# Features of a linear attention: queries without stacking, keys in 64-row halves

## The chip, the cores and the metric

One core of a Trainium2 chip runs the whole program. The metric is device time in microseconds of one execution, the median of the runs.

## The reference

Eight images of 256 channels and 32 x 32 points go through three layers. Layer 0 normalises groups of channels, takes queries, keys and values for eight heads of 32 channels, and does softmax attention over the 1024 points of an image, with a projection and a residual. Layer 1 is a linear attention; layer 2 routes tokens to eight experts. The change touches layer 1:

```python
q = to_heads(q) * scale
k = to_heads(k)
v = to_heads(v)
q_prime = jnp.exp(jnp.einsum('bhnd,fd->bhnf', q, proj))
k_prime = jnp.exp(jnp.einsum('bhnd,fd->bhnf', k, proj))
k_sum = k_prime.sum(axis=2)
D = jnp.einsum('bhnf,bhf->bhn', q_prime, k_sum)
D_inv = 1.0 / (D + 1e-06)
context = jnp.einsum('bhmf,bhmd->bhfd', k_prime, v)
out = jnp.einsum('bhnf,bhfd->bhnd', q_prime, context) * D_inv[..., None]
```

Every head has 32 channels and 128 features; `proj` is the same for all heads.

## The kernel before

The program has two parts. `images` takes the eight images one after the other, both attention layers for each; `routing` does the experts when all are done. Within `images` every engine has its own instruction stream, written out by hand in the order in which it is to run, and semaphores tie the streams together. Each engine's `back(it, ahead)` does one image from the layer 0 scores to the end of layer 1, and where `ahead` is true (seven of the eight images) it also does the first steps of the next image in between: its normalisation, its layer 0 projections (`front_tile`, `front_v`, `front_end`) and its rounding.

Products that need more than one pass's precision are split. A value is kept as `hi`, rounded, and `lo`, what is left of it, and a product is the sum of three: high by high, low by high, high by low. ScalarE writes `hi` out of PSUM, VectorE writes `lo` from PSUM and `hi`.

Layer 1 in one image goes like this on TensorE:

- The normalised tokens are turned to channels in two halves of 512 tokens (`norm_to_channels`, L534). ScalarE and VectorE take them as `xn_hi` and `xn_lo`.
- `project_tile` (L378) makes the four tiles `k0, k1, q0, q1` (128 channels, four heads each) for the first half of the tokens. After the second half is normalised, `project_v` (L386) makes V for the first token pairs, then the four tiles follow for the second half, and the last two V products.
- `key_features(tt)` (L615), for a block of 128 tokens: for each group of four heads three products, tokens x 128 channels by 128 channels x 512. The right operand (`pk_hi`, `pk_lo`) holds the projection four times, on the diagonal blocks, and zeros elsewhere. ScalarE takes the exponential of the 1024 features (L850) into a ring in `probs`, VectorE sums them over the blocks in `f_sum` (L1203, L1206).
- `context(tt)` (L623) multiplies the features with V, in column tiles of 32, one for each head of a group. Features of block `tt + 2` follow context `tt`.
- `query_features(n)` (L648), for head and half `n`: one product of 96 rows by 512 tokens. Its 96 rows are the three products of the split, stacked: SP copies `hi`, `hi` and `lo` of each head's 32 channels under each other into `q_st` by 24 DMAs (`stack`, L337), and `pst_q` holds the projection in the same way. ScalarE takes the exponential (L872). Between the queries stand the next image's layer 0 tiles, and `attend(u)` (L658), which multiplies query features with the context.
- Layer 0 uses the same buffer `q_st` for its queries, and `k_st` for its keys. SP is one queue in order: two query tiles of layer 1, the first tile of the next image, a wait until all query features are done (the buffer is free then), the other three tiles, then the image's stores. GpSimd sends the row of maxima into `q_st` (L304) ahead of the next image's scores (L478).

PSUM has eight banks, and each wait for a copy out of a bank stands in the code as a semaphore.

```python
if n >= 2:
    pe.wait_ge(qf_done, it * 2 * H + n - 1)
pe.matmul(ps[:, n % 2, :], pst_q[:, :], q_st[0:STACK, G * g + j, half * HALF:half * HALF + HALF],
          start=True, stop=True).then_inc(qf_mm, 1)
```

Of the kernel before, what the change touches and what calls it, by code (L numbers as in the profile page):

```python
# [27 lines left out]
P = 128  # L28
# [7 lines left out]
NF = 128  # L36
E = 8
# [31 lines left out]
WO_BANKS = 4, 6, 5, 7  # L69

# [38 lines left out]
def images(nc, x, consts, gn_w, gn_b, w0, b0_qk, b0_v, wp, bp, w1, wo, bo, proj4, gate_w, t3, ln2, gates):  # L109
    with ExitStack() as ctx:  # L110
# [26 lines left out]
        pst_q = sb("pst_q", [STACK, NF], F32R)  # L137
# [26 lines left out]
        pj_hi, pj_lo = (t_tok[:, i, 0:NF].bitcast(F32R) for i in (1, 2))  # L164
# [51 lines left out]
        stacked = [[sem(f"stacked{la}{j}") for j in range(2 * HG)] for la in range(2)]  # L216
# [37 lines left out]
        q_stack_free = sem("q_stack_free")  # L254
# [62 lines left out]
        def _(sp):  # L317
# [11 lines left out]
            def stack(it, layer, j):  # L329

                kind, g = TILES[layer][j]
                dst, src = (k_st, (hi, lo, hi)) if kind == "k" else (q_st, (hi, hi, lo))

                sp.wait_ge(qk_split[layer], it * 8 + 4 + j + 1 if layer else it * 8 + 2 * j + 2)
                for i in range(G):
                    for r in range(3):
                        sp.dma_start(dst[D * r:D * r + D, G * g + i, :].bitcast(F32),  # L337
                                     src[r][D * i:D * i + D, j, :].bitcast(F32)).then_inc(stacked[layer][j], 16)

            def front(ia):  # L340
                for j in range(2 * HG):
                    stack(ia, 0, j)
# [24 lines left out]
        def _(pe):  # L367
# [83 lines left out]
            def row_maxima(it):  # L451

                for n in range(H * TT):
                    h, qt = divmod(n, TT)
                    if n % (G * TT) == 0:
                        for j in range(n // (G * TT) * 2, n // (G * TT) * 2 + 2):
                            pe.wait_ge(stacked[0][j], it * TILE_DMAS + TILE_DMAS)
# [10 lines left out]
            def score(it, n):  # L468
# [4 lines left out]
                if half == 0 and n % SLOTS == 0:  # L473
                    for j in (2 * g, 2 * g + 1):
                        pe.wait_ge(stacked[0][j], it * TILE_DMAS + TILE_DMAS)
# [68 lines left out]
            def back(it, ahead):  # L544
# [58 lines left out]
                pe.wait_ge(qk_split[1], it * 8 + 4)  # L603
                project_v(1, 4, 2)
# [1016 lines left out]
```

## Time and profile before

| what | value |
|---|---|
| median of 3 runs | 1733.91 us (1728.39 to 1735.35) |
| the profiled execution, its own time | 1733.32 us |
| its span in the profile | 1731.6 us |
| busy: TensorE, VectorE, ScalarE | 1430.5, 1193.7, 930.7 us |
| mean granted clock of TensorE | 0.909 of full |

TensorE's rows are matmuls (PE) and weight loads (PEld). Matmuls overlap, so the distance from one row's start to the next row's start says what a matmul takes of the engine, and the length of a row says when its result is there. A row that merges several instructions gives their count. The idle time in front of a row and the work that ended it stand in brackets.

### The profile page before, as it was taken

What the parts mean: (1) busy time and instruction counts of PE and PEld (TensorE: products, weight loads), DVE (VectorE), ACT (ScalarE), POOL (GpSimd) and SP (SyncE); (2) the same over time, 40 slices, a digit from 0 to 9 for tenths busy, and PEclk for the clock granted to TensorE, in tenths of its full rate; (3) what the DMA queues carried; (4) which work ended last, traced back from release to release, by engine and by line L of the source; (5) the groups of instructions that cost most, each with busy time, mean ns of one, the idle gap of its engine ahead of it and who ended that gap; (6) DMA issues with size and microseconds to landing.
All of it is one profiled execution on the core that took longest, in us unless ns stands there. A gap on an engine that the chain in (4) does not pass through costs nothing. (4 is left out here: it accounts for less than half of the span.)

```text
span 1731.6 us, 25454 instructions
## 1 busy us (share of the span) xinstructions
PE 1430.5 (83%) x8772; PEld 807.5 (47%) x8772; DVE 1193.7 (69%) x1970; ACT 930.7 (54%) x1234; POOL 60.0 (3%) x61
## 2 busy tenths in 40 slices
PE   4898999899989898989999998989899988411145
PEld 3336643565346533753366336643565355211124
DVE  4697669856995598657976697669756973577612
ACT  3673658466855585557646774668366844100002
POOL 1000000000000000000000000000000000000330
PEclk9899999999999999999999999999999998655557
DMA  5402450047004600371035302450047003300339
GB/s 139 117 1 62 104 155 2 26 109 186 1 25 103 170 24 25 74 165 58 2 97 119 104 1 70 103 148 1 29 106 185 1 1 74 114 0 0 132 55 359
DMA packets 62255, 140.54 MB, mean 81 GB/s; under 512 B 12816, under 2 KB 33040, under 8 KB 62096
## 3 DMA queue, kind: packets, MB, share of 16 engines
q1 hardware_dynamic: 52624, 106.88, 24.6%
q0 software_dynamic: 9472, 31.72, 5.7%
q8 instruction: 77, 1.26, 0.3%
q14 instruction: 82, 0.67, 0.1%
HBM read 35.80 MB, written 27.00 MB: 36 GB/s over the span
## 5 line engine op out<-in xcount | busy, mean ns | idle before, releaser
L799 ACT ACTIVATE probs<-ps 128x1024 f32<-128x1024 f32 x512 | 490.5, 1035 | 100.3 <-PE ps L478 88.6
L1138 DVE TENSOR_TENSOR dacc<-dacc,probs 128x1024 f32<-128x1024 f32 x320 | 368.7, 1218 | 0.6 <-ACT probs L799 0.6
L478 PE MATMUL ps<-q_st,k_st 97*128 97x512 f32 x1024 | 325.1, 440 | 21.5 <-DMA q_st<-probs 16.3
L478 PEld LDWEIGHTS ps<-q_st,k_st 97*128 97x128 f32 x1024 | 178.4, 195 | 256.3 <-ACT probs L799 182.0
L510 PE MATMUL ps<-probs,v_sb 128*32 128x512 f32 x2048 | 276.7, 612 | 0.0
L1107 DVE RECIPROCAL rec<-ps 128x512 f32<-128x512 f32 x32 | 107.4, 3358 | 54.3 <-PE ps L492 54.3
L1457 ACT ACTIVATE t_out<-rps 128x512 f32<-128x512 f32 x16 | 8.9, 595 | 219.5 <-PE rps L1445 194.5
L1135 DVE TENSOR_TENSOR dacc<-probs 128x1024 f32<-128x1024 f32 x64 | 73.8, 1195 | 40.7 <-ACT probs L799 28.9
L850 ACT ACTIVATE probs<-ps 128x1024 f32<-128x1024 f32 x64 | 65.6, 1025 | 59.1 <-PE ps L615 59.1
L510 PEld LDWEIGHTS ps<-probs,v_sb 128*32 128x32 f32 x2048 | 44.4, 109 | 102.9 <-issue 78.0
L378 PE MATMUL ps<-xn_hi,w_hi 128*128 128x512 f32 x256 | 82.6, 404 | 8.8 <-DVE xn_lo L1050 8.3
L752 ACT ACTIVATE v_sb<-ps 128x512 f32<-128x512 f32 x64 | 37.2, 592 | 96.8 <-PE ps L386 96.8
L516 PE MATMUL ps<-h_sb,wp_sb 128*128 128x512 f32 x128 | 68.1, 670 | 18.5 <-DVE h_sb L1114 18.5
L872 ACT ACTIVATE probs<-ps 128x512 f32<-128x512 f32 x128 | 69.0, 595 | 23.7 <-PE ps L648 23.5
L1206 DVE TENSOR_TENSOR dacc<-dacc,probs 128x1024 f32<-128x1024 f32 x48 | 58.7, 1223 | 31.4 <-ACT probs L850 31.4
L378 PE MATMUL ps<-xn_hi,w_lo 128*128 128x512 f32 x256 | 80.1, 394 | 0.0
L378 PE MATMUL ps<-xn_lo,w_hi 128*128 128x512 f32 x256 | 79.5, 392 | 0.0
L985 DVE SCALAR_TENSOR_TENSOR lo<-ps,b_sb,hi 128x512 fp32r<-128x512 f32 x64 | 47.8, 747 | 40.5 <-ACT hi L741 40.5
L1172 DVE TENSOR_TENSOR lo<-ps,hi 128x512 fp32r<-128x512 f32 x64 | 42.7, 688 | 40.6 <-ACT hi L823 40.6
L386 PE MATMUL ps<-w_hi,xn_hi 128*128 128x256 f32 x256 | 57.1, 306 | 15.9 <-DVE xn_lo L1166 15.9
L658 PE MATMUL ps<-probs 128*32 128x512 f32 x512 | 65.9, 635 | 4.2 <-ACT probs L872 4.2
L615 PE MATMUL ps<-pk_hi,hi 128*128 128x512 f32 x128 | 56.5, 441 | 5.9 <-issue 5.1
(212 smaller groups left out, 2092.3 us busy)
## 6 DMA issues: line engine op xcount, KB each, us to landing
q_st<-hi SPq DMA_DIRECT2D x256, 128.0 KB, 2.4
k_st<-hi SPq DMA_DIRECT2D x128, 128.0 KB, 2.3
q_st<-lo SPq DMA_DIRECT2D x128, 128.0 KB, 2.4
probs<-in_x POOLq DMA_DIRECT2D x8, 1024.0 KB, 5.4
k_st<-lo SPq DMA_DIRECT2D x64, 128.0 KB, 2.3
t_sb<-in_x POOLq DMA_DIRECT2D x8, 1024.0 KB, 5.2
t_rows<-t_tok SPq DMA_DIRECT2D x8, 1024.0 KB, 6.0
ln_rows<-t_sb SPq DMA_DIRECT2D x8, 1024.0 KB, 7.1
```

Source lines behind the costliest of these rows:

```text
L378: mm = pe.matmul(ps[:, bank, :], a[:, kc, j * P:j * P + P], b[:, kc, half * HALF:half * HALF + HALF], start=i == 0, stop=i == 3 * KC - 1)
L478: mm = pe.matmul(ps[:, 2 * (n % BANKS) + i, :], k_st[0:STACK + 1, h, kt * P:kt * P + P], q_st[0:STACK + 1, h, half * HALF:half * HALF + HA ...
L510: mm = pe.matmul(ps[D * j:D * j + D, 6, :], v_sb[:, kt, D * h:D * h + D], exponentials(j), start=kt == 0, stop=kt == TT - 1, tile_position ...
L516: mm = pe.matmul(ps[:, bank, :], wp_sb[:, kc, o * P:o * P + P], h_sb[:, kc, half * HALF:half * HALF + HALF], start=kc == 0, stop=kc == KC - 1)
L658: mm = pe.matmul(ps[D * j:D * j + D, bank + u % 2, :], ctx_t[:, k, D * j:D * j + D], probs[:, Q_SLOT + n // 2 % Q_RING, n % 2 * HALF:n % 2 ...
L799: act.activation(probs[:, n % RING, :], two_banks(2 * (n % BANKS)), ACT.Exp, scale=QK_SCALE).then_inc(exp_done, 1)
L850: act.activation(probs[:, tt % RING, :], two_banks(2 * (tt % 2)), ACT.Exp).then_inc(kf_done, 1)
L872: act.activation(probs[:, Q_SLOT + n // 2 % Q_RING, n % 2 * HALF:n % 2 * HALF + HALF], ps[:, n % 2, :], ACT.Exp, scale=PERF_SCALE).then_in ...
L1107: main.add(dve.reciprocal(rec[:], ps[:, 7, :]))
L1135: ins = dve.tensor_tensor(acc, probs[:, (n - 2) % RING, :], probs[:, n % RING, :], ALU.add)
L1138: ins = dve.tensor_tensor(acc, acc, probs[:, n % RING, :], ALU.add)
L1206: ins = dve.tensor_tensor(f_sum, f_sum, probs[:, tt % RING, :], ALU.add)
```

## The change

Four things change.

- Query features read `hi` and `lo` in place, in 32-row tiles. For a pair of heads, whose channels lie in neighbouring quarters of the rows, the three products of the split go out by turns, head after head, into two PSUM banks. A pair waits until both banks are copied out, where a single head waited for its own.
- Key features take the heads in pairs of 64 rows: for each group of four heads the three products have two matmuls of 256 columns, one for each pair, into different banks. The features of a head lie elsewhere in the ring, which `feature_at` gives.
- Layer 1's stacks fall away, and with them the semaphores and SP's wait for the query features. SP stacks the next image's four tiles one after the other.
- In the second half of the tokens the first two V products stand ahead of the wait for the normalised tokens, in banks 2 and 3, and the tiles come in the order q0, q1, k0, k1, in banks 6, 7, 4 and 5.

```diff
+PAIRS = 2
+ROWS = P // PAIRS
+SECOND_HALF = (2, 6), (3, 7), (0, 4), (1, 5)
+def feature_at(h):
+
+    g, pair, i = h // G, h % G // 2, h % 2
+    return (pair * HG * 2 + g * 2 + i) * NF
...
             def back(it, ahead):
-                for j in (2, 3):
-                    stack(it, 1, j)
                 if ahead:
-                    stack(it + 1, 0, 0)
-
-                    sp.wait_ge(qf_mm, it * 2 * H + 2 * H)
-                    sp.sem_inc(q_stack_free, 1)
-                    for j in (1, 2, 3):
-                        stack(it + 1, 0, j)
+                    front(it + 1)
...
                 pe.wait_ge(t_tok_done, it * 4 + 4)
+                for pair in (0, 1):
+                    project_v(1, 2 + pair, pair)
                 pe.wait_ge(xn_act, it * 4 + 4)
                 pe.wait_ge(xn_dve, it * 4 + 4)
-                for pair in (0, 1):
-                    project_v(1, pair, pair)
-                for j, bank in enumerate((2, 3, 6, 7)):
-                    if j >= 2:
-                        pe.wait_ge(qk_split[1], it * 8 + j - 1)
+                for n, (j, bank) in enumerate(SECOND_HALF):
+                    pe.wait_ge(qk_split[1], it * 8 + n + 1)
                     project_tile(1, bank, j, 1)
-                    if ahead and j == 1:
-                        pe.wait_ge(v_done[1], it * 4 + 2)
+                    if ahead and n == 1:
                         group_means(it + 1)
-                pe.wait_ge(qk_split[1], it * 8 + 4)
-                project_v(1, 4, 2)
+                project_v(1, 0, 2)
                 if ahead:
                     group_variances(it + 1)
-                project_v(1, 5, 3)
+                pe.wait_ge(v_done[1], it * 4 + 1)
+                project_v(1, 2, 3)
...
                     for g in range(HG):
                         for i, (left, right) in enumerate(((hi, pk_hi), (lo, pk_hi), (hi, pk_lo))):
-                            mm = pe.matmul(ps[:, 2 * (tt % 2) + g, :], left[:, g, tt * P:tt * P + P], right[:, :],
-                                           start=i == 0, stop=i == 2)
+                            for pair in range(PAIRS):
+                                rows = slice(ROWS * pair, ROWS * pair + ROWS)
+                                mm = pe.matmul(ps[:, 2 * (tt % 2) + pair, 2 * NF * g:2 * NF * g + 2 * NF],
+                                               left[rows, g, tt * P:tt * P + P],
+                                               right[rows, 2 * NF * pair:2 * NF * pair + 2 * NF],
+                                               start=i == 0, stop=i == 2)
                     mm.then_inc(kf_mm, 1)
...
-                for j in (2, 3):
-                    pe.wait_ge(stacked[1][j], it * TILE_DMAS + TILE_DMAS)
...
                     if n >= 2:
-                        pe.wait_ge(qf_done, it * 2 * H + n - 1)
-                    pe.matmul(ps[:, n % 2, :], pst_q[:, :], q_st[0:STACK, G * g + j, half * HALF:half * HALF + HALF],
-                              start=True, stop=True).then_inc(qf_mm, 1)
+                        pe.wait_ge(qf_done, it * 2 * H + n - 1 + 1)
+                    for i, (left, right) in enumerate(((pj_hi, hi), (pj_lo, hi), (pj_hi, lo))):
+                        for m in (n, n + 1):
+                            rows = slice(D * (m % G), D * (m % G) + D)
+                            mm = pe.matmul(ps[:, m % 2, :], left[rows, :],
+                                           right[rows, HG + g, half * HALF:half * HALF + HALF],
+                                           start=i == 0, stop=i == 2)
+                    mm.then_inc(qf_mm, 2)
...
-                for r, part in enumerate((pj_hi, pj_lo, pj_hi)):
-                    rows = slice(D * r, D * r + D)
-                    dve.tensor_copy(pst_q[rows, :], part[rows, :].bitcast(F32))
```

ScalarE's and VectorE's loops over the second half follow the same table, and the features' readers use `feature_at`. The line numbers of the changed kernel lie one to three behind those of before in this part.

Three places show the instructions themselves. The first is TensorE behind the second `norm_to_channels` (L534 before, L535 now), where the V products (L386, L387) begin; before:

```order
L534 MATMUL ps<-cst,dacc 128x128 [waits ln1_done]
L534 MATMUL ps<-cst,dacc 128x128 x7
L386 MATMUL ps<-w_hi,xn_hi 128x256 [waits xn_dve,xn_act,t_tok_done]
L386 MATMUL ps<-w_hi,xn_hi 128x256
L386 MATMUL ps<-w_lo,xn_hi 128x256 x2
L386 MATMUL ps<-w_hi,xn_lo 128x256 x2
```

And now:

```order
L535 MATMUL ps<-cst,dacc 128x128 [waits ln1_done]
L535 MATMUL ps<-cst,dacc 128x128 x7
L387 MATMUL ps<-w_hi,xn_hi 128x256 [waits t_tok_done]
L387 MATMUL ps<-w_hi,xn_hi 128x256
L387 MATMUL ps<-w_lo,xn_hi 128x256 x2
L387 MATMUL ps<-w_hi,xn_lo 128x256 x2
```

The waits for `xn_act` and `xn_dve` stand now 12 rows further on, on the first `project_tile` of the second half.

The second place is TensorE in the key features, one block (L615 before, L616 now) behind a context block (L623, L626); before:

```order
L623 MATMUL ps<-probs,v_sb 32x128 x7
L615 MATMUL ps<-pk_hi,hi 128x512 [waits kf_done]
L615 MATMUL ps<-pk_hi,lo 128x512
L615 MATMUL ps<-pk_lo,hi 128x512
L615 MATMUL ps<-pk_hi,hi 128x512
```

And now:

```order
L626 MATMUL ps<-probs,v_sb 32x128 x7
L616 MATMUL ps<-pk_hi,hi 128x256 [waits kf_done]
L616 MATMUL ps<-pk_hi,hi 128x256
L616 MATMUL ps<-pk_hi,lo 128x256 x2
L616 MATMUL ps<-pk_lo,hi 128x256 x2
```

Each product of 512 columns has become two of 256, one after the other, twelve in a block where there were six.

The third place is TensorE in the queries (L648 before, L650 now), between an attend block (L658, L662) and the next image's tile (L378, L379); before:

```order
L658 MATMUL ps<-probs 32x512 x7
L648 MATMUL ps<-q_st,pst_q 128x512 [waits qf_done] x2
L378 MATMUL ps<-xn_hi,w_hi 128x512 [waits qk0_split]
L378 MATMUL ps<-xn_hi,w_hi 128x512
L378 MATMUL ps<-xn_hi,w_lo 128x512 x2
```

And now:

```order
L662 MATMUL ps<-probs 32x512 x7
L650 MATMUL ps<-hi,pj_hi 128x512 [waits qf_done]
L650 MATMUL ps<-hi,pj_hi 128x512
L650 MATMUL ps<-hi,pj_lo 128x512 x2
L650 MATMUL ps<-lo,pj_hi 128x512 x2
L379 MATMUL ps<-xn_hi,w_hi 128x512 [waits qk0_split]
```

Two matmuls, each with its own wait, have become six with one wait ahead of all.

## Rows read from the trace of the kernel before

**Rows 1.** Busy time by stretch: PE, PEld, DVE, ACT, POOL; clock, DMA share, GB/s.

```profile
529.00:547.00 18.00, 17.23 (x177) 11.50 (x177) 11.56 (x12) 10.23 (x11) 0.00 (x0) 1.00 0.65 147
...
587.00:601.00 14.00, 9.42 (x52) 5.97 (x54) 2.56 (x10) 8.77 (x13) 0.56 (x1) 0.77 0.96 254
```

**Rows 2.** Groups of instructions, the first V product: busy, mean ns, idle before, releaser.

```profile
L386 PE MATMUL ps<-w_hi,xn_hi 128*128 128x256 f32 x256 | 57.1, 306 | 15.9 <-DVE xn_lo L1166 15.9
```

**Rows 3.** Timeline of TensorE, V products and the first key features: start us, us.

```profile
516.67 0.40 PE L386 MATMUL ps<-w_lo,xn_hi 128*128 128x256 f32 x2
516.91 0.40 PE L386 MATMUL ps<-w_hi,xn_lo 128*128 128x256 f32 x2
...
529.23 0.47 PE L615 MATMUL ps<-pk_hi,hi 128*128 128x512 f32 x1 [0.73 <-issue]
```

**Rows 4.** Timeline of TensorE, key features and context, and the stage's end.

```profile
532.20 0.65 PE L623 MATMUL ps<-probs,v_sb 128*32 128x128 f32 x16
532.77 0.50 PE L615 MATMUL ps<-pk_hi,hi 128*128 128x512 f32 x1
533.11 0.40 PE L615 MATMUL ps<-pk_hi,lo 128*128 128x512 f32 x1
533.35 0.39 PE L615 MATMUL ps<-pk_lo,hi 128*128 128x512 f32 x1
...
534.37 0.64 PE L623 MATMUL ps<-probs,v_sb 128*32 128x128 f32 x16
...
546.99 0.73 PE L648 MATMUL ps<-q_st,pst_q 96*128 96x512 f32 x2
```

**Rows 5.** Groups of ScalarE between 529 and 547 us.

```profile
L850 ACT ACTIVATE probs<-ps 128x1024 f32<-128x1024 f32 x8 | 8.2, 1025 | 7.1 <-PE ps L615 7.1
L770 ACT ACTIVATE xn_hi<-probs 128x1024 fp32r<-128x1024 f32 x2 | 2.1, 1052 | 0.0
```

**Rows 6.** Lines L615 and L623: durations ns min/median/max, first and last start.

```profile
L615 PEld LDWEIGHTS ps<-pk_hi,lo x128: 187/189/190, 168.1 to 1449.8; 128*128 128x128 f32 x128
...
L623 PEld LDWEIGHTS ps<-probs,v_sb x1024: 105/110/111, 171.0 to 1452.1; 128*32 128x32 f32 x171
L623 PE MATMUL ps<-probs,v_sb x1024: 272/273/298, 171.0 to 1452.2; 128*32 128x128 f32 x171
```

**Rows 7.** Timeline of TensorE in the query stage.

```profile
552.78 0.63 PE L648 MATMUL ps<-q_st,pst_q 96*128 96x512 f32 x2
553.25 0.62 PE L378 MATMUL ps<-xn_hi,w_hi 128*128 128x512 f32 x2
...
554.71 1.92 PE L658 MATMUL ps<-probs 128*32 128x512 f32 x16
...
558.59 0.99 PE L648 MATMUL ps<-q_st,pst_q 96*128 96x512 f32 x2
559.42 0.63 PE L378 MATMUL ps<-xn_hi,w_hi 128*128 128x512 f32 x2
...
560.90 1.92 PE L658 MATMUL ps<-probs 128*32 128x512 f32 x16
```

**Rows 8.** Timeline of ScalarE, the pair of exponentials ahead of 558.59.

```profile
557.96 1.06 ACT L872 ACTIVATE probs<-ps 128x512 f32<-128x512 f32 x2
```

**Rows 9.** Timelines of GpSimd, SP and TensorE where the next image begins.

```profile
591.86 0.56 POOL L304 DMA_DIRECT2D q_st<-probs  x1 [90.48 <-DVE probs L1069]
...
594.62 0.38 SPq L355 DMA_DIRECT2D t_rows<-t_tok  x1
...
595.06 2.07 PE L478 MATMUL ps<-q_st,k_st 97*128 97x512 f32 x4 [1.87 <-DMA q_st<-probs]
```

**Rows 10.** DMA issues: queue, count, KB each, median us from issue to landing.

```profile
q_st<-lo SPq DMA_DIRECT2D x128, 128.0 KB, 2.4
...
q_st<-probs POOLq DMA_DIRECT2D x8, 32.0 KB, 3.3
gates<-g_sb SPq DMA_DIRECT2D x8, 32.0 KB, 5.6
```

More of the change, by code:

```diff
@@ L136, in images @@
         bpv_sb = sb("bpv_sb", [P, KC])
-        pst_q = sb("pst_q", [STACK, NF], F32R)
+        pj_hi = sb("pj_hi", [P, NF], F32R)
+        pj_lo = sb("pj_lo", [P, NF], F32R)
         pk_hi = sb("pk_hi", [P, G * NF], F32R)
@@ L215, in images @@
         v_done = [sem("v0_done"), sem("v1_done")]
-        stacked = [[sem(f"stacked{la}{j}") for j in range(2 * HG)] for la in range(2)]
+        stacked = [sem(f"stacked{j}") for j in range(2 * HG)]
         sq_done = sem("sq_done")
@@ L327, in _, with stack @@
             sp.wait_ge(ones_row, 1)
-            def stack(it, layer, j):
-                kind, g = TILES[layer][j]
+            def stack(it, j):
+                kind, g = TILES[0][j]
                 dst, src = (k_st, (hi, lo, hi)) if kind == "k" else (q_st, (hi, hi, lo))
-                sp.wait_ge(qk_split[layer], it * 8 + 4 + j + 1 if layer else it * 8 + 2 * j + 2)
+                sp.wait_ge(qk_split[0], it * 8 + 2 * j + 2)
                 for i in range(G):
@@ L456, in row_maxima @@
                         for j in range(n // (G * TT) * 2, n // (G * TT) * 2 + 2):
-                            pe.wait_ge(stacked[0][j], it * TILE_DMAS + TILE_DMAS)
+                            pe.wait_ge(stacked[j], it * TILE_DMAS + TILE_DMAS)
                     if n >= 2:
@@ L474, in score @@
                     for j in (2 * g, 2 * g + 1):
-                        pe.wait_ge(stacked[0][j], it * TILE_DMAS + TILE_DMAS)
+                        pe.wait_ge(stacked[j], it * TILE_DMAS + TILE_DMAS)
                 for i in range(2):
@@ L666, in back @@
                         query_features(G * u + 2 * half)
-                        query_features(G * u + 2 * half + 1)
                         if ahead:
@@ L679, in back @@
                                 mm = pe.matmul(ps[:, 7, (HG * G + h) * D:(HG * G + h) * D + D],
-                                               f_sum[:, h * NF:h * NF + NF], ones[:, 0:D], start=True, stop=True)
+                                               f_sum[:, feature_at(h):feature_at(h) + NF], ones[:, 0:D], start=True, stop=True)
                             mm.then_inc(ctx_t_mm, 1)
@@ L819, in take_norm, with round_half @@
                                        ACT.Copy).then_inc(xn_act, 1)
-                def round_half(j, half, bank):
-                    act.wait_ge(qk_mm[1], it * 8 + 4 * half + j + 1)
+                def round_half(n, j, half, bank):
+                    act.wait_ge(qk_mm[1], it * 8 + n + 1)
                     act.activation(hi[:, j, half * HALF:half * HALF + HALF], ps[:, bank, :], ACT.Copy).then_inc(qk_hi[1], 1)
@@ L828, in back @@
                 take_tokens(1, (2, 3))
-                round_half(0, 0, 6)
+                round_half(0, 0, 0, 6)
                 ln_rstd(1, TT // 2, TT // 2)
                 for j, bank in ((1, 7), (2, 4), (3, 5)):
-                    round_half(j, 0, bank)
+                    round_half(j, j, 0, bank)
                 take_norm(1)
                 for pair in (0, 1):
-                    take_v(it, 1, pair, pair)
-                for j, bank in enumerate((2, 3, 6, 7)):
-                    round_half(j, 1, bank)
-                take_v(it, 1, 4, 2)
+                    take_v(it, 1, 2 + pair, pair)
+                for n, (j, bank) in enumerate(SECOND_HALF):
+                    round_half(4 + n, j, 1, bank)
+                take_v(it, 1, 0, 2)
                 if ahead:
                     group_rstd(it + 1)
-                take_v(it, 1, 5, 3)
+                take_v(it, 1, 2, 3)
                 for tt in range(TT):
@@ L1167, in take_norm, with split_half @@
                                           ALU.subtract).then_inc(xn_dve, 1)
-                def split_half(j, half, bank):
-                    dve.wait_ge(qk_hi[1], it * 8 + 4 * half + j + 1)
+                def split_half(n, j, half, bank):
+                    dve.wait_ge(qk_hi[1], it * 8 + n + 1)
                     cols = slice(half * HALF, half * HALF + HALF)
@@ L1189, in back @@
                     group_statistics(it + 1)
-                for j, bank in enumerate((2, 3, 6, 7)):
-                    split_half(j, 1, bank)
-                    if ahead and j == 2:
+                for n, (j, bank) in enumerate(SECOND_HALF):
+                    split_half(4 + n, j, 1, bank)
+                    if ahead and n == 2:
                         group_distances(it + 1)
```

16 lines of the change are left out of this document (7 added, 9 removed).

## The prediction

> **What bounds the kernel now.** The chain of waits that ended last covers only the routing behind the eight images, which the change does not touch, so I read the images by other views: busy time by stretch of one image, then TensorE's timeline, ScalarE's and VectorE's groups in the same stretch, and last the DMA issues. Image 2 (here 500 to 601 us) stands for all eight; the next one begins its scores at 595.06 [rows 9].
>
> In the key-feature stretch TensorE is busy 17.23 of 18 us, VectorE 11.56 and ScalarE 10.23 [rows 1]: TensorE sets that stage. One step there, from one context block to the next, takes 534.37 - 532.20 = 2.17 us: 0.57 for the 16 context matmuls and 1.60 for six feature matmuls of 512 columns, 0.24 each, plus 0.10 on the first one and about as much before the next context, where the array goes over between column tiles and the full array [rows 4]. The stage runs from 529.23 [rows 3] to 546.99 [rows 4]: 17.8 us. Ahead of it TensorE stands still 15.9 us in total over the eight images, 2.0 each, in front of the first V product, until VectorE has written the low part of the normalised second half [rows 2]. In the query stage behind it the cycle from one attend block to the next is 560.90 - 554.71 = 6.19 us, with hardly an idle row on TensorE; the one soft place is the second query pair, whose 0.83 us (558.59 to 559.42, against 0.47 at 552.78) is a wait for ScalarE's exponentials, which end at 559.02 [rows 7, 8].
>
> **The order of the V products (A).** The first two V products need only first-half tokens. They now stand ahead of the wait for the second half, into other banks. One V product is 12 matmuls of 256 columns, at 0.24 us for two [rows 3], so two of them take 2.9 us and cover the 2.0 us of waiting whole. What follows them keeps its length: four projected tiles, two more V products, and the copy of the last V, on which the key features wait as before. The new second-half order puts queries first and keys last; all are waited for together. Gain 2.0 us an image; bounds 1.5 (a later wait for the group statistics takes some) and 2.5.
>
> **Key features (B).** A 512-column product over four heads with zeros becomes two 256-column products over 64 rows each, in different banks. No row of this trace has two row tiles beside each other; the nearest are column tiles. There 16 matmuls that take 273 ns each [rows 6] go through in 0.57 us [rows 4], four abreast, and their loads of 32 columns do not hold them up. I take the same for two row tiles: 0.12 us for a pair, from the 256-column rows [rows 3]. A feature block is then six pairs, 0.72 us, plus 0.20 for the two changes of tiling that it has today as well: 0.92 against 1.60. TensorE's step would be 1.49 us; VectorE's and ScalarE's shares now show. The chain, from the first feature matmul: the first block is out at 0.95, so exponentials 0 and 1 (1.025 us each [rows 5]) end at 2.0 and 3.0; ScalarE's two roundings of the next image, 1.05 each [rows 5], stand between exponentials 1, 2 and 3, so that exponential 3 ends at 6.9; then TensorE leads again (context 0.57, features 0.92), exponentials 5, 6 and 7 end at 9.6, 11.0 and 12.5, and the last context ends at 13.1. Against 17.8 that is 4.7; I take **4.6**. Bounds: nothing at all or a small loss, if the tiles run in turn (a rival below), and 5.5, if only TensorE's own work counted.
>
> The Trainium skill speaks against the full gain (TensorE: Matmul & The Clock Gate, section Measured speedup vs the span model): four 32-row tiles of 512 columns ran 3.07 times as fast as untiled ones, not 4 times. With that ratio as a loss on every pair the time would be, by estimate, 1721 us; no run here shows a row tile yet.
>
> **Query features (C).** This costs time. Before, one matmul of 512 columns on 96 stacked rows did a head; now a pair of heads takes three products, two abreast: 3 x 0.235 = 0.71 us instead of 2 x 0.235 = 0.47. The stage also changes tiling around each pair, where before it did so only around attend: 0.1 us a change by the first-matmul rows [rows 4]. A pair thus takes 0.9 us. The first three pairs, up to the first attend, add 0.33 to 0.43 each: 1.1. In each of the next two 6.19 us cycles the first pair's extra disappears in the wait at 558.59; the second may begin only when both earlier exponentials are done, at 559.02, and its front tile then starts 0.9 later instead of 0.4: 0.5 a cycle, 1.0. The last attend waits for ScalarE anyway and adds nothing. Cost **2.1 us** an image. Bounds: 1.0 (no extra drain) and 7.2 (tiles in turn).
>
> **The 24 stacking DMAs, and the queue behind them (D).** Layer 1's stacks go, and with them TensorE's wait for them, which today ends before it is reached (no idle row stands ahead of 546.99 [rows 4]): gain nothing. SP's queue is in order, though. The next image's four stacks no longer wait for the queries, each tile takes 12 issues, and all would be out earlier; the stores of 1 MB each, issued today at 594.62 and just after, move ahead of the row of maxima that GpSimd sends at 591.86 and for which TensorE waits 1.87 us at 595.06 [rows 9]. That DMA lands in 3.3 us today, with stacks in flight. Bounds: 2.4, as a stack lands, which would gain 0.9, and 5.6, as the small gates store behind two big stores does, which would cost 2.3 [rows 10]. The first has the same queue, the second the same neighbours; neither is nearer, and I take the middle, **a cost of 0.7** on seven images.
>
> The three copies dropped from the preparation run once, beside the first image's projections: nothing. The table of head positions changes addresses only.
>
> **Sum.** 8 x (-2.0 - 4.6 + 2.1) + 7 x 0.7 = -31.1 us. The last image has no next one to interleave; I give it the same terms without D. The profiled execution took 1733.32 us, 0.6 below the median of 1733.91, so **1702 us**, 1.8% faster. The likeliest case's own range is 1686 to 1718, from B between 3.5 and 5.5 and D between its bounds.
>
> **Rivals.**
> 1. *Row tiles run in turn.* If TensorE does not put two row tiles side by side, a feature block is 12 x 0.12 + 0.20 = 1.64 us, no less than the 1.60 of today: B becomes +0.3. A query pair is 6 x 0.235 + 0.2 = 1.6 us, and C becomes 7.2 (3.3 up to the first attend, then 1.7, 1.7 and 0.5). 8 x (-2.0 + 0.3 + 7.2) + 4.9 = +49: **1782 us**, slower. It decides from a pair's spacing of about 0.2 us on. For it: no row shows row tiles abreast. Against it: the column tiles.
> 2. *Weight loads in turn.* A load of 128 columns takes 189 ns, one of 32 columns 110 [rows 6], which is 0.82 ns a column, so some 105 ns in which a load path is taken. If the two halves' loads share it, a feature block is 12 x 0.105 + 0.2 = 1.46 us, B only -1.1, while a query pair's six loads still fit under 0.71. 8 x (-2.0 - 1.1 + 2.1) + 4.9 = -3: **1730 us**, no change. Against it: four column tiles' loads don't hold up the 0.57 us.
> 3. *The row of maxima lands late.* D at its upper bound, 2.3: 8 x -4.5 + 16 = -20, **1713 us**. The mechanism is that the semaphore of the small DMA comes only after big stores that were queued ahead. The Trainium skill states this (DMA: Bandwidth & Descriptors, section Queues, rings and completion order): an increment lands only after every earlier write of that DMA engine, across its queues. The 5.6 us of the gates store agrees, though that store shares its queue.
> 4. *The clock falls.* Where TensorE was busy 9.42 of 14 us the granted clock was 0.77, where 17.23 of 18 it was 1.00 [rows 1]. In the new key-feature stage it is busy about 11.9 of 13.1, nearer the second. Were the whole stage at half rate (1.2 GHz), its step would be 2.8 us, over today's 2.17, B some +5, and 8 x (-2.0 + 5 + 2.1) + 4.9 = +46: **1779 us**.
>
> **How the numbers follow.** Forecast 0.62, late row of maxima 0.13, weight loads in turn 0.10, tiles in turn 0.09, clock 0.06. The range that leaves out 2 in 10 takes in the forecast's own range, rival 3 and rival 2, and leaves rivals 1 and 4 out: 1684 to 1732. A measurement here tells 0.5% (8.7 us) from no change. The forecast and rival 3 are faster by more (0.75), and rivals that hold in part, a clock that falls once, would be too: 0.77; rival 2 is the same, 0.11; rivals 1 and 4 are slower, 0.12.
>
> **What would show it.** Right: pairs of feature matmuls starting a few ns apart, pairs 0.12 us apart; the stage at about 13 us; no idle row ahead of the first V product; query pairs of 0.9 us and an attend cycle of 6.7; an image period some 4 us shorter. Wrong: pairs 0.2 us apart or loads of one half behind the other's; TensorE's wait ahead of the first score over 3 us; a granted clock below 1.00 among the key features.

## The result and the profile after

| | before | after |
|---|---|---|
| median | 1734.63 us (1728.39 to 1735.73) | 1689.44 us (1681.61 to 1691.97, 4 runs) |
| ratio of the runs, 95% interval | | 0.974 (0.970 to 0.978) |
| the profiled execution | 1733.32 us | 1681.61 us |
| span; mean granted clock | 1731.6 us; 0.909 | 1679.8 us; 0.910 |

The change makes the kernel 45 us faster by the medians, where 32 were predicted; between the two profiled executions it is 51.7 us.

To see where the time went I cut every image (0 to 7) at the first rows of its stages and added up the distances over the eight images. **att**: from the first score to the first transpose of `norm_to_channels`; **A**: to the first key-feature matmul; **B**: to the first query-feature matmul; **C**: to the first matmul with `wo`; **rest**: to the next image's first score. What lies outside the images differs by 3 us or less between before and after. All sums in us:

| kernel | att | A | B | C | rest | profiled | median |
|---|---|---|---|---|---|---|---|
| before | 725.5 | 194.4 | 142.1 | 224.2 | 140.0 | 1733.32 | 1734.63 |
| after | 713.5 | 172.1 | 103.1 | 247.3 | 141.0 | 1681.61 | 1689.44 |
| e1 order alone | 727.5 | 172.3 | 142.1 | 222.0 | 142.3 | 1711.96 | 1713.10 |
| e2 key halves alone | 727.5 | 198.7 | 119.1 | 236.5 | 146.3 | 1734.41 | 1727.32 |
| e3 order and halves | 723.0 | 172.1 | 103.0 | 220.2 | 143.1 | 1667.77 | 1674.14 |
| e4 queries alone | 725.0 | 195.7 | 142.1 | 247.8 | 141.9 | 1757.12 | 1758.89 |
| e5 = e3, idle products at the start | 721.5 | 172.1 | 103.1 | 224.6 | 146.7 | 1675.86 | 1672.97 |
| e6 = e5, and at the end | 721.6 | 172.3 | 104.1 | 223.2 | 139.1 | 1669.08 | 1660.92 |
| e7 = after, tile after tile | 719.0 | 172.0 | 103.4 | 248.1 | 142.7 | 1689.57 | 1689.57 (one run) |
| e8 = after, stores held | 719.2 | 171.9 | 102.9 | 248.0 | 142.8 | 1696.48 | 1696.71 |
| e9 = after, stores late | 714.0 | 172.2 | 103.1 | 246.9 | 141.4 | 1683.30 | 1686.64 |
| **e10 = e6, stores late** | 705.4 | 172.3 | 103.8 | 220.7 | 139.5 | 1649.93 | **1652.97** |
| e11 = e10 with the row-tile queries | 712.5 | 172.3 | 103.1 | 248.0 | 145.7 | 1689.17 | 1687.85 |

The stages are those of one execution, which lies 8 us under its kernel's median for the changed kernel, 6 for e3 and 3 for e10, and 7 and 8 us over it for e2 and e6, so times are compared by the medians.

**The V products** answer to [rows 2]: the groups of instructions after, the same matmuls, and TensorE's timeline (start us, us) around the first of them.

```profile
L387 PE MATMUL ps<-w_hi,xn_hi 128*128 128x256 f32 x256 | 55.4, 298 | 0.0
```

```profile
503.59 1.09 PE L535 MATMUL ps<-cst,dacc 128*128 128x128 f32 x8
504.44 0.48 PE L387 MATMUL ps<-w_hi,xn_hi 128*128 128x256 f32 x2
```

The 15.9 us of waiting are gone, and no other row has them.

**The key features** answer to [rows 1, 4]: busy time by stretch, and TensorE's timeline for one block and its context.

```profile
517.30:530.30 13.00, 11.90 (x226) 9.19 (x226) 11.28 (x11) 9.77 (x10) 0.00 (x0) 1.00 0.01 2
```

```profile
519.97 0.39 PE L616 MATMUL ps<-pk_hi,hi 64*128 64x256 f32 x2
520.19 0.28 PE L616 MATMUL ps<-pk_hi,lo 64*128 64x256 f32 x2
520.30 0.28 PE L616 MATMUL ps<-pk_lo,hi 64*128 64x256 f32 x2
...
520.66 0.28 PE L616 MATMUL ps<-pk_lo,hi 64*128 64x256 f32 x2
520.87 0.64 PE L626 MATMUL ps<-probs,v_sb 128*32 128x128 f32 x16
521.44 0.38 PE L616 MATMUL ps<-pk_hi,hi 64*128 64x256 f32 x2
```

A row of two is a pair of halves. From 520.19 to 520.66 there are four distances between pairs, 0.118 us each; a block takes 520.87 - 519.97 = 0.90 us and a step 521.44 - 519.97 = 1.47. The clock is 1.00 over the whole stage, TensorE is busy 11.90 of 13 us, VectorE 11.28: no engine waits much.

**The queries** answer to [rows 7]: TensorE's timeline, one cycle from attend (L662) to attend.

```profile
539.58 1.92 PE L662 MATMUL ps<-probs 128*32 128x512 f32 x16
541.43 0.50 PE L650 MATMUL ps<-hi,pj_hi 32*128 32x512 f32 x2
541.77 0.39 PE L650 MATMUL ps<-hi,pj_lo 32*128 32x512 f32 x2
...
543.36 0.62 PE L379 MATMUL ps<-xn_lo,w_hi 128*128 128x512 f32 x2
543.95 0.50 PE L650 MATMUL ps<-hi,pj_hi 32*128 32x512 f32 x2
544.29 0.39 PE L650 MATMUL ps<-hi,pj_lo 32*128 32x512 f32 x2
544.52 0.39 PE L650 MATMUL ps<-lo,pj_hi 32*128 32x512 f32 x2
544.84 0.73 PE L379 MATMUL ps<-xn_hi,w_hi 128*128 128x512 f32 x2
545.42 0.62 PE L379 MATMUL ps<-xn_hi,w_lo 128*128 128x512 f32 x2
545.88 0.62 PE L379 MATMUL ps<-xn_lo,w_hi 128*128 128x512 f32 x2
546.43 1.92 PE L662 MATMUL ps<-probs 128*32 128x512 f32 x16
```

The cycle is 546.43 - 539.58 = 6.85 us, with no idle time on TensorE. Two projection matmuls take 545.88 - 545.42 = 0.46 inside their own tiling. The two ahead of a pair take 543.95 - 543.36 = 0.59, the two behind it 545.42 - 544.84 = 0.58; the first and the third row of the pair take 0.34 and 0.32 where the middle one takes 0.23. Each change of tiling is paid twice, on the last rows before it and on the first rows behind it.

**The queue of SyncE and the row of maxima** answer to [rows 9, 10]: the timelines where image 3 begins, then the DMA issues (KB, median us to landing).

```profile
571.79 0.39 SPq L356 DMA_DIRECT2D t_rows<-t_tok  x1
575.65 0.37 SPq L359 DMA_DIRECT2D ln_rows<-t_sb  x1
```

```profile
577.83 0.57 POOL L312 DMA_DIRECT2D q_st<-probs  x1 [86.05 <-DVE probs L1069]
```

```profile
581.97 1.44 PE L479 MATMUL ps<-q_st,k_st 97*128 97x512 f32 x4 [1.08 <-DMA q_st<-probs]
```

```profile
q_st<-probs POOLq DMA_DIRECT2D x8, 32.0 KB, 3.4
gates<-g_sb SPq DMA_DIRECT2D x8, 32.0 KB, 2.1
```

The stores do run ahead of the row of maxima now, 10.2 and 6.3 us before the first score, but the row lands about as fast as it did (3.4 us, before 3.3).

### The profile page after: what moved, and what is told of

It is laid out like the page before. It is cut to its first block and busy times, and to the rows that moved or that the text cites. A ratio compares the mean times of both kernels' runs of the same rounds, so it can differ in the third digit from the quotient of the medians.

```text
span 1679.8 us, 26496 instructions
## 1 busy us (share of the span) xinstructions
PE 1403.9 (84%) x9412; PEld 793.1 (47%) x9412; DVE 1193.1 (71%) x1967; ACT 932.2 (55%) x1234; POOL 60.5 (4%) x61
## 5 line engine op out<-in xcount | busy, mean ns | idle before, releaser
L479 PE MATMUL ps<-q_st,k_st 97*128 97x512 f32 x1024 | 319.6, 435 | 16.4 <-DMA q_st<-probs 14.2
L479 PEld LDWEIGHTS ps<-q_st,k_st 97*128 97x128 f32 x1024 | 175.9, 192 | 247.3 <-ACT probs L802 176.0
L379 PE MATMUL ps<-xn_hi,w_hi 128*128 128x512 f32 x256 | 88.7, 428 | 8.3 <-DVE xn_lo L1050 8.3
L379 PE MATMUL ps<-xn_hi,w_lo 128*128 128x512 f32 x256 | 80.6, 396 | 0.0
L379 PE MATMUL ps<-xn_lo,w_hi 128*128 128x512 f32 x256 | 80.2, 395 | 0.0
L662 PE MATMUL ps<-probs 128*32 128x512 f32 x512 | 66.4, 639 | 1.5 <-ACT probs L875 1.5
L826 ACT ACTIVATE hi<-ps 128x512 fp32r<-128x512 f32 x64 | 38.1, 596 | 42.6 <-PE ps L379 42.6
L795 ACT ACTIVATE h_sb<-ps 128x512 f32<-128x512 f32 x32 | 19.2, 599 | 75.0 <-PE ps L511 75.0
L1225 DVE SCALAR_TENSOR_TENSOR dacc<-ps,dacc 128x512 f32<-128x512 f32 x32 | 22.1, 692 | 54.1 <-ACT dacc L866 54.1
```

The source lines that it names most:

```text
L379: mm = pe.matmul(ps[:, bank, :], a[:, kc, j * P:j * P + P], b[:, kc, half * HALF:half * HALF + HALF], start=i == 0, stop=i == 3 * KC - 1)
L479: mm = pe.matmul(ps[:, 2 * (n % BANKS) + i, :], k_st[0:STACK + 1, h, kt * P:kt * P + P], q_st[0:STACK + 1, h, half * HALF:half * HALF + HA ...
L662: mm = pe.matmul(ps[D * j:D * j + D, bank + u % 2, :], ctx_t[:, k, D * j:D * j + D], probs[:, Q_SLOT + n // 2 % Q_RING, n % 2 * HALF:n % 2 ...
```

## The experiments

Edits are to the kernel before or to the changed one, as said; the table above has each kernel's stages.

**e1: the order of the V products alone** (part A of the change, as its diff shows it, in the kernel before; SyncE's wait for the second-half tiles follows the new order).

```diff
-                sp.wait_ge(qk_split[layer], it * 8 + 4 + j + 1 if layer else it * 8 + 2 * j + 2)
+                sp.wait_ge(qk_split[layer], it * 8 + 2 + j + 1 if layer else it * 8 + 2 * j + 2)
```

> The kernel before with the order of the second half alone: the first two V products ahead of the wait, queries first, keys last; features and stacks as before. Theory one (the terms add up, and what is over in the result is TensorE's clock): TensorE's 2.0 to 2.2 us of waiting per image goes and nothing takes its place, about -18 us, 1717 us. Theory two (the queries read in place, with their DMAs gone, gave what is over): the same -18 us here. No change would mean that the wait only moves to the copy of the last V.

1713.10 us, ratio 0.989 (0.985 to 0.993): -20.9. Stage A lost 22.1 us, and no other stage moved by more than 2.3. Without a half-rate stretch an image's stage went from 23.8 to 21.6; in the three images where before shows one it went from 25.3 to 21.6.

**e2: the key features in halves alone** (part B, with `feature_at`).

```diff
-                            mm = pe.matmul(ps[:, 2 * (tt % 2) + g, :], left[:, g, tt * P:tt * P + P], right[:, :],
+                            for pair in range(PAIRS):
```

> The kernel before with the key features in 64-row halves alone. Both theories: pairs 0.12 us apart, the block 0.92 us, the stage 13 us instead of 17.8, which alone would be -39 us. But the stacked queries are issued from 525.2 to 541.4 and land by about 543.5, while the stage would now end at 542.2: a wait of about 1 us per image for the stacks, so -31 us, 1703 us.

1727.32 us, ratio 0.995 (0.992 to 0.999). That is 6.6 us less than before, where 31 were expected. TensorE's timeline of e2, and its busy time in the stretch behind:

```profile
548.46 1.20 PE L660 MATMUL ps<-q_st,pst_q 96*128 96x512 f32 x2 [3.03 <-DMA q_st<-lo]
```

```profile
546.90:560.60 13.70, 12.14 (x38) 10.26 (x39) 1.73 (x3) 3.96 (x8) 0.00 (x0) 0.50 0.07 15
```

The key features end earlier, and TensorE then waits for the stacked queries, 15.5 us over the eight images. In three images the granted clock then stood at half rate (1.2 GHz), in this one, image 2, for 13.7 us, and stage C grew from 28.3 to 33.9 and 33.0 us in images 2 and 3. Of the 23 us that stage B lost in this profile, C took 12.3 back, rest 6.3 and A 4.3. The wait is shown; that it makes the clock fall is argued from the order of the two.

**e3: the edits of e1 and e2 together, queries stacked as before.**

> Order of the second half and key halves together, queries still stacked by DMAs. The query tiles come first in the second half, so the stacks start some 5 us earlier than before and land about 2 us ahead of the first query product. Theory one: -7.1 us per image without the 3.0 us that the queries in row tiles cost, about -57 us, 1678 us, faster than the changed kernel. Theory two: what is over came from the queries' side, so this one is slower than the changed kernel's 1689, near 1700.

1674.14 us, ratio 0.968 (0.963 to 0.972): 15 us faster than the whole change. B is as short as in the changed kernel (103.0), and no wait for a query stack is left among TensorE's waits: in the new order the queries of the second half are projected first, so their stacks set out earlier. The key halves need the new order to pay: alone they gave 6.6 us, the order alone 20.9, both together 59.8.

**e4: the queries in row tiles alone** (part C, with the layer-1 stacks taken out).

```diff
-                    pe.matmul(ps[:, n % 2, :], pst_q[:, :], q_st[0:STACK, G * g + j, half * HALF:half * HALF + HALF],
-                              start=True, stop=True).then_inc(qf_mm, 1)
+                    for i, (left, right) in enumerate(((pj_hi, hi), (pj_lo, hi), (pj_hi, lo))):
+                        for m in (n, n + 1):
```

> The kernel before with the queries in 32-row tiles alone, no stacks in layer 1. Theory one: +3.0 us per image, about +24 us, 1758 us, slower. Theory two: no slower than before, 1720 to 1735, with a shorter attention stage because the DMAs are gone or the stores come earlier.

1758.89 us, ratio 1.016 (1.012 to 1.020): +24.9 us. Stage C grew by 23.6 us and nothing was gained elsewhere.

**e5 and e6: the clock.** Idle products, whose results nobody reads, keep TensorE busy in the waits at an image's start (e5) and, besides, at the end of the attention stage (e6); the rest is e3.

```diff
+            def warm(bank, count):
+                for i in range(count):
+                    pe.matmul(ps[:, bank, :], w0_hi[:, 0, 0:P], w0_hi[:, 0, 0:HALF], start=True, stop=True)
...
+                warm(1, 7)
                 pe.wait_ge(bound_ready, ia + 1)
...
+                if it:
+                    warm(1, 4)
                 pe.wait_ge(max_row, it * 16 + 16)
...
+                warm(0, 9)
                 pe.wait_ge(h_done, it * UNITS + UNITS)
                 for o in range(KC):
                     project_heads(1, o, 4 + o)
+                warm(0, 6)
                 norm_to_channels(it, 0)
```

The first two places are e5, all four e6.

> Key halves and new order with stacked queries, as in the run before, plus idle products whose results nobody reads: seven of 512 columns after the next image's last V product, where TensorE waits 1.7 us, and four ahead of the wait for the row of maxima, where it waits 1.1 us. Theory one (what was over in the result is the clock, which falls to 1.2 GHz where an image ends and is still low for the next image's first scores): the low stretches there go, every image's attention stage takes 88 us as in the images that missed them, against 90.4 on average, and the first scores come some 0.5 us earlier; 7 x 2.5 = -17 us or more, 1655 us. Theory three (the attention stage differs for another reason, a DMA or a bank): no change, or some us slower by the products themselves.

> The same, and idle products also at the end of the attention stage, nine ahead of the wait of 2.3 us for the last head's output and six ahead of the wait of 1.6 us for the normalised tokens. Theory one: the low stretch that stands there in every image (TensorE's projection takes 5.4 us in it, 3.7 without) goes too, -1.7 us an image more, -14 us, 1641 us. Theory three: no change against the run without them.

e5: 1672.97 us, 0.964 (0.961 to 0.967); e6: 1660.92 us, 0.956 (0.953 to 0.959). The half-rate stretches inside the images went from 85 us (e3) to 75 and 31. e6 is 13 us faster than e3, e5 no faster than e3 beyond its runs' spread, and both missed what the clock theory expected (1655 and 1641 us). The attention stage stayed at 721.5, with most images at 90 to 92 us: in images 1, 2 and 6 of e5 the clock was at full rate at the first scores and something else held them up, and the theory that put it all on the clock fell.

**e7: the products of one row tile ahead of its neighbour's.** In the changed kernel's key features the loop over the tiles goes outside, and in its queries the loop over the two heads.

```diff
-                        for i, (left, right) in enumerate(((hi, pk_hi), (lo, pk_hi), (hi, pk_lo))):
-                            for pair in range(PAIRS):
+                        for pair in range(PAIRS):
+                            for i, (left, right) in enumerate(((hi, pk_hi), (lo, pk_hi), (hi, pk_lo))):
...
-                    for i, (left, right) in enumerate(((pj_hi, hi), (pj_lo, hi), (pj_hi, lo))):
-                        for m in (n, n + 1):
+                    for m in (n, n + 1):
+                        for i, (left, right) in enumerate(((pj_hi, hi), (pj_lo, hi), (pj_hi, lo))):
```

> The changed kernel with the products of one tile issued one after the other before those of its neighbour, in the key features and in the queries. If two row tiles run abreast only because neighbours in the order lie in different rows, a key block has about 10 steps of 0.12 us instead of 6, the stage some 16 us instead of 12.9, and a query pair 5 steps of 0.235 instead of 3, 0.5 us more: about +3.5 us and +3 us an image, +50 us. If TensorE reorders matmuls by itself, nothing changes.

No difference: B 103.4 and C 248.1 (103.1 and 247.3 in the changed kernel), and 1689.57 us in one run. TensorE's timeline of e7:

```profile
520.28 0.39 PE L616 MATMUL ps<-pk_hi,hi 64*128 64x256 f32 x2
520.50 0.29 PE L616 MATMUL ps<-pk_hi,lo 64*128 64x256 f32 x2
520.62 0.29 PE L616 MATMUL ps<-pk_lo,hi 64*128 64x256 f32 x2
520.74 0.29 PE L616 MATMUL ps<-pk_hi,hi 64*128 64x256 f32 x2
```

The program has the three products of one tile, then three of the other. The rows, sorted by start, still show pairs, the two starts 10 ns apart: a matmul for a free tile starts ahead of earlier ones that wait for a busy tile. The Trainium skill (TensorE: Matmul & The Clock Gate, section The mechanism) has matmuls start strictly in program order; these rows show otherwise, and the measurement decides.

**e8, e9 and e10: why an attention stage takes 88 or 91 us.** In the changed kernel images 4 to 7 take 88 us and images 1 to 3 91; before, all but the last take over 90. Two views of image 5, VectorE's and ScalarE's timelines, before:

```profile
959.91 0.23 DVE L1263 COPY g_sb<-ps 128x64 f32<-128x64 f32 x1 [2.00 <-PE ps L541]
966.25 1.23 DVE L1135 TENSOR_TENSOR dacc<-probs 128x1024 f32<-128x1024 f32 x1 [6.11 <-issue]
```

```profile
959.22 5.61 ACT L799 ACTIVATE probs<-ps 128x1024 f32<-128x1024 f32 x6 [2.49 <-PE ps L478]
967.50 4.91 ACT L799 ACTIVATE probs<-ps 128x1024 f32<-128x1024 f32 x5 [2.68 <-DVE dacc L1135]
```

and after:

```profile
934.07 0.23 DVE L1263 COPY g_sb<-ps 128x64 f32<-128x64 f32 x1 [2.03 <-PE ps L542]
937.03 2.36 DVE L1135 TENSOR_TENSOR dacc<-probs 128x1024 f32<-128x1024 f32 x2 [2.74 <-ACT probs L802]
```

```profile
933.37 10.63 ACT L802 ACTIVATE probs<-ps 128x1024 f32<-128x1024 f32 x11 [2.52 <-PE ps L479]
```

The copy of the gates is the last work in the body of VectorE's loop over the images, the sum over the exponentials the first of the next turn. Between them VectorE stood 6.1 us before and 2.7 after, though the exponentials it needs were done 3.6 us after the first score; before, ScalarE filled the six ring places and waited 2.7 us. In that gap the trace has packets of kind "instruction" on queue q14, 8 KB each, and in images 1 to 6 of either kernel the first sum starts 1.86 to 2.13 us after one of them. The last image is written out behind the loop, has none there, and its first sum comes 3.65 us after the first score. So I took the gap for VectorE's own code, fetched again at the jump, behind the two 1 MB stores in the DMA engines. SyncE issues a stack every 0.63 us, and 24 fewer of them let the stores start at -10.2 and -5.9 us from image 5's first score instead of -1.2 and -0.6. The edits hold the stores back, to just about the first score (e8) or past the jump (e9 on the changed kernel, e10 on e6).

```diff
+                sp.wait_ge(gate_max, it + 1)
                 sp.dma_start(t3_rows[bass.ds(it, 1)].rearrange("o p t c -> p (o t) c"), t_tok[:]).then_inc(stored, 16)
```

```diff
+                if ahead:
+                    sp.wait_ge(exp_done, it * NS + NS + 16)
                 sp.dma_start(t3_rows[bass.ds(it, 1)].rearrange("o p t c -> p (o t) c"), t_tok[:]).then_inc(stored, 16)
```

> The changed kernel, whole, with SyncE's store of t_rows (and so of ln_rows behind it) held until VectorE's maximum of the gates (gate_max), which ends about 0.6 us ahead of an image's first score. The changed kernel issues the two stores 10.2 and 5.9 us ahead of the first score, the kernel before 1.2 and 0.6 us ahead, because 24 stackings of 0.63 us stand ahead of them on SyncE. Theory one: VectorE jumps back to the head of its loop over the images about 1.7 us after the first score, its code comes by DMA, and where the 1 MB stores fill the DMA engines it comes late; so the sums over the exponentials start late (7.7 to 8.8 us after the first score in most images of the kernel before, 4.4 to 5.5 in the changed one), the ring of exponentials fills and ScalarE waits. It expects the first sum at 5.5 to 9 us in images 1 to 6 again, the attention stage at 90.5 to 92 us in each of them (the sum over eight images 720 to 728 us in place of 713.5) and 5 to 12 us more in the profiled run. Theory two: the stores do not reach VectorE's code, and four images at 88 us in the changed kernel are the clock's doing near the first scores. It expects the first sum and the attention stage as in the changed kernel, 712 to 719 us.

> The changed kernel, whole, with the two stores of an image held until 17 exponentials of the next image are done, some 15 us after its first score and past the jump of VectorE's loop. Theory one (late code): the first sum comes 3.6 to 4.5 us after the first score in every image, and the attention stage takes 88 us wherever no half-rate stretch of the clock lies on the first scores: 704 to 712 us over the eight images, time 1672 to 1684 us. Theory two (clock alone): attention 712 to 719 us, time 1681 to 1692 us as the changed kernel.

> The best version so far (new order of the products, key features in halves, queries stacked as before, idle products ahead of the two waits), with the two stores held until 17 exponentials of the next image are done. There the clock is at full rate at the first scores, and the attention stage still takes 90.4 to 91.8 us in five of eight images, with the first sum 7.6 to 7.8 us after the first score. Theory one (late code): the first sum at 3.6 to 4.5 us in every image, the attention stage at 88 us in all but the first: 704 to 708 us in place of 721.6, time 1644 to 1653 us. Theory two (something else in these images): attention as before, 718 to 724 us, time 1659 to 1669 us.

e10: 1652.97 us, ratio 0.954 (0.951 to 0.957), the best of all. Its attention stage takes 88.0 to 88.2 us in images 1 to 6, with the first sum at 4.3 to 4.6 us, where e6 has 7.6 to 7.8 in five of six. VectorE in image 5 of e6, then of e10:

```profile
926.21 2.36 DVE L1156 TENSOR_TENSOR dacc<-probs 128x1024 f32<-128x1024 f32 x2 [6.13 <-issue]
```

```profile
913.43 2.36 DVE L1158 TENSOR_TENSOR dacc<-probs 128x1024 f32<-128x1024 f32 x2 [2.97 <-ACT probs L822]
```

and the DMA's view of the 6 us from the same first scores on, its busy tenths and the code packets, e6 and then e10:

```profile
DMA  9978999999999999999999999999999999999999
...
q14 instruction: 2, 0.02, 0.6%
```

```profile
DMA  1201100100000000001000000000000000100000
...
q14 instruction: 3, 0.02, 1.1%
```

That the late stores alone bring the first sum forward and shorten the attention stage is shown: 16 us of it between the two profiles, and 8.0 us of the kernel's time by the medians (1660.92 to 1652.97). That the packets are VectorE's code is inferred from their kind and their times.

e8: 1696.71 us, 0.979 (0.977 to 0.981); e9: 1686.64 us, 0.974 (0.970 to 0.978), no different from the changed kernel. Both expectations were half wrong, and together they show a second cause. In e8 the first sum came 5.8 to 6.8 us after the first score, as expected of the late code, but three images with it took only 88.5 us; e9's attention stage and time lie where the rival, the clock alone, had them. (e8 also holds the stores of the last image, to 20.4 us behind its first matmul with `wo` instead of 9.1, and what lies outside the images takes 7 us longer: its time is no price of the attention stage.) The images from 1 on that take 90.8 us in e8 and e9 are just those with a half-rate stretch over the first scores. In the changed kernel images 1 to 3 have one and 4 to 7 have none; busy time there from the first score of image 3 and of image 5 on (the clock is the third number from the right):

```profile
582.70:589.50 6.80, 6.48 (x20) 3.00 (x19) 2.88 (x4) 4.79 (x5) 0.71 (x1) 0.50 0.17 28
932.60:939.40 6.80, 6.45 (x33) 3.16 (x34) 2.59 (x4) 6.03 (x7) 0.71 (x1) 1.00 0.10 26
```

In the same 6.8 us TensorE does 20 matmuls at half rate and 33 at full rate. So a first sum at 5.8 us costs 0.5 us, a half-rate stretch over the first scores some 2.7, and the two hardly add. A first sum at 7.7 us costs 2.3 to 2.5 us in images 1 and 3 of e6; in its images 2, 5 and 6, where a half-rate stretch of 3.4 us begins 11.3 to 11.6 us after the first score, it costs 3.5 to 3.7. The changed kernel's stores are out of the way already, which is why e9 brings nothing.

**e11: the row-tile queries in e10's surroundings.**

> The changed kernel, whole, with the idle products and the late stores of the best version (e10), so that the two differ in nothing but the query part of the change. Theory one (the query part costs 1.7 us a layer ahead of the first projection of heads and 1.4 us behind it, and nothing else of the change differs): the stages of the queries 22 to 26 us longer over the eight images than in e10, the attention stage 704 to 708 us as there, time 1671 to 1680 us against 1653. Theory two (the query part gives something back, because 24 DMAs of every image are gone from SyncE and so its queue, the stores or the code come earlier): the attention stage or the wait for the row of maxima shorter than in e10, time 1655 to 1669 us.

1687.85 us, ratio 0.972 (0.968 to 0.976): 34.9 us slower than e10, more than either theory said. In the profiles stage C is 27.3 us longer, and att and rest another 13, where images 2 and 6 began late. TensorE's timeline, image 2:

```profile
402.88 0.94 PE L458 MATMUL ps<-w_hi 128*128 128x512 f32 x3 [0.81 <-issue]
406.19 0.80 PE L458 MATMUL ps<-w_hi 128*128 128x512 f32 x1 [2.37 <-issue]
406.78 1.91 PE L487 MATMUL ps<-q_st,k_st 97*128 97x512 f32 x4
```

TensorE stopped for 2.4 us between two idle products that wait for nothing, and the clock fell to half for 10.2 us at its end. An instruction packet of 16 KB on queue q8 runs from 403.3 to 404.8, over the beginning of that gap. That it is TensorE's code fits; it was not tried. The idle products are not needed for it: e1, e2 and e3, which have none, show such a stop once each, of 5.6, 6.8 and 4.8 us, right ahead of an image's first score, with a packet on q8 in it and half the clock over the scores that follow. TensorE's timeline of e1, image 6:

```profile
1127.00 2.05 PE L479 MATMUL ps<-q_st,k_st 97*128 97x512 f32 x4 [5.55 <-issue]
```

The changed kernel, e4 and e10 show no such stop, and nothing here says what decides it, so these 13 us are not shown to belong to the query part.

## Why the prediction came out as it did

Time, range and sign held, but two of its steps missed and the largest remainder lies where it had no term. By its own steps:

- **A, -2.0 an image:** the wait is gone, and 2.2 us with it. In three images half a rate of clock went as well, so 2.8 on average (e1).
- **B, -4.6:** 4.9. Block 0.90 us (predicted 0.92), step 1.47 (1.49), pairs 0.118 apart (0.12), stage 12.9 (13.1). Two 64-row tiles run side by side at full gain, so the loss by 3.07 out of 4, taken from the Trainium skill (TensorE: Matmul & The Clock Gate, section Measured speedup vs the span model), doesn't hold for two tiles (a pair 0.118 us, against 0.24 for two untiled matmuls of the same length); four were not run. Rivals 1 and 2 fall with this, rival 4 with the clock of 1.00.
- **C, +2.1: this term missed, the measurement is 2.9.** The query pair takes 544.84 - 543.95 = 0.89 as predicted, but "0.1 us a change" counted a change once. It costs about 0.1 on the rows before it and 0.1 on the rows behind it, so a pair between projections costs 0.59 - 0.46 and 0.58 - 0.46 more, outside its own 0.89. A cycle grew by 0.66 instead of 0.5, and the way to the first attend by 1.6 instead of 1.1.
- **D, +0.7 on seven images: missed, nothing.** TensorE's waits for the row of maxima are 14.2 us in total, 16.3 before, its landing 3.4 against 3.3, so rival 3 falls. With the stores held back the row lands in 2.7 (e8, e9): the early stores do slow it, and before, with the stacks in flight, it took as long. The upper bound itself was made by the neighbours that left: the gates store lands in 2.1 us instead of 5.6 [rows 10]. That agrees with the rule of completion order in the Trainium skill (DMA: Bandwidth & Descriptors, section Queues, rings and completion order): no big store stands ahead of the small one any more.
- **Not in the sum:** the attention stage, 12 us shorter in the profile. The prediction followed the earlier stores to the row of maxima, and not to VectorE's jump, where the first sum now starts 4.4 to 5.5 us after the first score instead of 5.9 to 8.8. How much of the 12 us is the stores' is not separated. Kernels with the query part spread by as much: 713.5 us in the changed one, 719.0 in e7, 719.2 in e8, whose stores set out just ahead of the first score, and 725.0 in e4, whose stores are as early as the changed kernel's. They have a half-rate stretch over the first scores in three, five, four and six of images 1 to 7, and no run shows that the change decides that number.

Against the terms of the sum the profile has A -6.3 us over the eight images, B -2.2, C +6.3, rest with D -3.9, att -12.0 and -2.6 outside the images: the 20.6 us between the forecast and the profiled execution, of which the median keeps 12.6. A and C miss by as much in opposite directions, so that the time fell into the range is in part luck.

The query part is a loss in the whole: its stage costs 23 us against before and 27 against e3, what it gives back in attention is not certain. The changed kernel has 10 us less there than e3 (713.5 against 723.0), e7 with the same parts 4 less, and e4, the query part alone, as much as before (725.0 and 725.5). e10 has 705.4 with the queries still stacked.

## What to carry to other kernels

Two row tiles double the rate, but price each change of tiling on both of its sides: row tiles pay in a stage that changes tiling anyway (the key features), not where each short group stands between full-array matmuls and replaces products that were stacked into one already (the queries: a pair takes 0.89 us where two stacked matmuls took 0.47). When DMAs are taken out of an in-order queue, follow what stands behind them to everything that shares the DMA engines at its new time, and look there also at what an engine does first behind a loop's jump. Try the parts of a change apart: the best version here keeps two of three, adds idle products, and holds two stores back.

## What the runs showed of the hardware

- Two row tiles run abreast whatever the order of issue: with all three products of one tile first, the pairs still start 10 ns apart (e7).
- VectorE's first instruction behind the loop's jump came 4.3 to 8.8 us after the first score in before, after and the best version; with big stores in flight 7.6 to 7.8 in five images of e6, without them 4.3 to 4.6 in six of e10. In the written-out last image, without a jump, it came at 3.6 to 3.7 in these kernels.
- A change of tiling costs about 0.1 us on the rows ahead of it and 0.1 on those behind it: two projection matmuls take 0.59 and 0.58 us there instead of 0.46.
- Half-rate stretches of 3.4 to 13.7 us recur inside the images; idle products ahead of the waits cut them from 85 us (e3) to 31 (e6), and e6 is 13 us faster than e3 by the medians.
